# Attention and mixture-of-experts layer: TensorE's side tasks moved directly behind the products with the values

**Profiler page.** How to read it: one execution, slowest core, us unless ns; L and a number is a source line. 1 busy time by engine, 2 the same in 40 slices (tenths; PEclk the granted TensorE clock), 3 DMA queues, 4 the chain that set the end, 5 groups by cost and what they waited for, 6 DMA issues and landing times.

```text
span 532.0 us, 8536 instructions
## 1 busy us (share of the span) xinstructions
PE 469.9 (88%) x2806; PEld 149.4 (28%) x2806; DVE 439.5 (83%) x962; ACT 348.1 (65%) x704; POOL 245.0 (46%) x388
## 2 busy tenths in 40 slices
PE   6489988989999989997999979998899979998866
PEld 4122222322233213331232212332232212332342
DVE  6899799989898989899798977979789988962247
ACT  3036788787776667676777667776677668777311
POOL 7669511460457237562358226563332225222552
PEclk9577999999999999999999989999999999999978
DMA  7311001200120002100120002100120000000001
GB/s 253 109 41 57 28 2 57 73 0 4 51 77 1 2 23 86 43 0 23 46 82 2 1 22 65 64 1 1 43 83 26 2 21 1 3 4 21 0 2 38
DMA packets 19636, 19.38 MB, mean 36 GB/s; under 512 B 3845, under 2 KB 17285, under 8 KB 19593
## 3 DMA queue, kind: packets, MB, share of 16 engines
q1 hardware_dynamic: 18632, 18.06, 10.3%
q10 hardware_dynamic: 960, 0.79, 0.4%
HBM read 3.23 MB, written 2.10 MB: 10 GB/s over the span
## 4 chain that ended last, share of the span: by engine, by line
PE 58%; DVE 20%; ACT 11%; POOL 5%; issue 5%; DMA 0%; POOLq 0%; ACTq 0%; DVEq 0%
PE pv_bank L870 18%; PE a_bank L846 12%; DVE neg_max L632 11%; PE d_bank L929 6%; ACT probs L566 5%; PE d_bank L857 4%; ACT prod L554 4%; PE a_bank L929 4%; PE a_bank L896 3%; PE d_bank L916 2%; PE d_bank L925 2%; PE d_bank L900 1%; PE d_bank L931 1%; DVE prod L670 1%; POOL sum L440 1%
## 5 line engine op out<-in xcount | busy, mean ns | idle before, releaser
L632 DVE TENSOR_REDUCE neg_max<-d_bank 128x1 f32<-128x512 f32 x512 | 331.0, 682 | 46.8 <-PE d_bank L857 44.6
L566 ACT ACTIVATE probs<-a_bank 128x512 f32<-128x512 f32 x512 | 278.2, 599 | 89.3 <-PE a_bank L846 88.7
L846 PE MATMUL a_bank<-q_rows,k_rows 64*128 64x512 bf16 x512 | 169.5, 389 | 23.7 <-ACT prod L554 11.4
L857 PE MATMUL d_bank<-k_rows,q_rows 64*128 64x512 bf16 x512 | 175.3, 397 | 9.9 <-DMA k_rows<-qk_parts 8.0
L870 PE MATMUL pv_bank<-probs,v_ones 128*32 128x512 f32 x1024 | 138.2, 612 | 0.0
L440 POOL TENSOR_TENSOR sum<-prod 128x512 f32<-128x512 f32 x29 | 36.9, 1273 | 147.3 <-ACT prod L554 126.6
L846 PEld LDWEIGHTS a_bank<-q_rows,k_rows 64*128 64x128 bf16 x512 | 37.5, 93 | 201.0 <-ACT probs L566 125.6
L857 PEld LDWEIGHTS d_bank<-k_rows,q_rows 64*128 64x128 bf16 x512 | 37.7, 94 | 31.3 <-DVE neg_max L632 21.8
L929 PE MATMUL d_bank<-w_exp,xn_t 128*128 128x512 f32 x82 | 45.2, 633 | 0.0
L670 DVE TENSOR_TENSOR prod<-d_bank,combine_w 128x512 f32<-128x512 f32 x35 | 24.1, 689 | 24.2 <-PE d_bank L931 18.0
L554 ACT ACTIVATE prod<-a_bank,combine_w 128x128 f32<-128x128 f32 x92 | 26.2, 370 | 24.7 <-PE a_bank L931 7.6
(11 more groups left out here) (121 smaller groups left out, 460.0 us busy)
## 6 DMA issues: line engine op xcount, KB each, us to landing
q_rows<-qk_parts SPq DMA_DIRECT2D x96, 64.0 KB, 2.1
k_rows<-qk_parts SPq DMA_DIRECT2D x84, 64.0 KB, 2.1
x_all<-x SPq DMA_DIRECT2D x8, 256.0 KB, 6.2
layer_out<-y SPq DMA_DIRECT2D x7, 256.0 KB, 2.0
k_rows<-qk_parts ACTq DMA_DIRECT2D x12, 64.0 KB, 2.1
w_exp<-experts SPq DMA_DIRECT2D x1, 512.0 KB
q_rows<-max_rows SPq DMA_DIRECT2D x32, 16.0 KB
q_rows<-zero_rows SPq DMA_DIRECT2D x6, 64.0 KB
```

The source lines that it names most:

```text
L566: act.activation(probs[:, a % NPROBS, :], a_tile("st", a)[:, :], ACT.Exp).then_inc(a_done, 1)
L632: V.reduce_max(neg_max[:, n % 2, t, c:c + 1], d_tile("s", u)[:, :], AX_X, negate=True)\
L846: T_.matmul(a_tile("st", a)[:, :], k_rows[b % 2][strip, pair, keys], q_rows[b % 2][strip, pair, :], start=True, stop=True).then_inc(a_fill ...
L857: T_.matmul(d_tile("s", u)[:, :], q_rows[b % 2][strip, pair, queries], k_rows[b % 2][strip, pair, :], start=True, stop=True).then_inc(d_fi ...
```

**Starting point.**

| | before |
|---|---|
| time, median of 3 runs | 535.21 us (533.76 to 537.75) |
| profiled execution: time, span | 533.79 us, 532.0 us |
| PE (TensorE) busy | 469.9 us, 88% |
| DVE (VectorE) busy | 439.5 us, 83% |
| ACT (ScalarE) busy | 348.1 us, 65% |
| POOL (GpSimd) busy | 245.0 us, 46% |
| granted TensorE clock, mean | 0.966 |

**Task.**

```python
HEADS, HEAD = 16, 8
q = split_heads(_tlin(x, w_q, s_q, b_q))            # x @ w.T * s + b
k = split_heads(_tlin(x, w_k, s_k, b_k))
v = split_heads(_tlin(x, w_v, s_v, b_v))
scores = jnp.einsum('bhqd,bhkd->bhqk', q, k) / jnp.sqrt(jnp.float32(HEAD))
ctx = jnp.einsum('bhqk,bhkd->bhqd', softmax(scores), v)
attn = _tlin(merge_heads(ctx), w_o, s_o, b_o)
...
gate_probs = softmax(x @ gate_w.T + gate_b)          # 10 entries, 8 of them true experts
weights, selected = jax.lax.top_k(gate_probs, 2)
expert_out = jnp.einsum('td,edh->teh', x, expert_w) + expert_b
out = jnp.einsum('te,teh->th', combine_w, expert_out)
...
x = x + attention(layernorm(x))
x = x + experts(layernorm(x))
```

**Change tried.** Every task moves to a slot that ends in a product with the values (slot 3 of each four), where TensorE runs it after that product. Before, three of the 22 stood so (slots 23, 27, 47). Six of the sixteen places now hold two tasks, no work is added or taken away. The tasks' order changes as well (the second half of e1 goes from slot 4 to 35), and with it GpSimd's order (the split of the next batch's first maxima, split0, now goes ahead of mix3), and the slots of the second statistics and the gate. In the body after the last, e3a and e3b of the batch before the last go from slot 7 to 30.

```diff
 TASKS = (
-    (1, "e1a", -2, "D"), (4, "e1b", -2, "A"), (6, "ctx1", -1, "D"), (9, "rows1", 0, "A"), (12, "ctx_t", -1, "A"),
-    (14, "v", 1, "D"), (16, "proj", -1, "D"), (20, "xn_t", 2, "A"), (21, "rows2", 0, "A"), (23, "q", 2, "A"),
-    (26, "xn2_t", -1, "A"), (27, "k", 2, "A"), (30, "logits", -1, "D"), (33, "e2a", -2, "D"), (36, "e2b", -2, "D"),
-    (38, "ctx0", 0, "D"), (41, "rows3", 0, "A"), (44, "e3a", -2, "D"), (47, "e3b", -2, "A"), (53, "rows0", 1, "A"),
-    (57, "e0a", -1, "D"), (60, "e0b", -1, "A"),
+    (3, "e1a", -2, "D"), (7, "ctx1", -1, "D"), (11, "rows1", 0, "A"), (11, "ctx_t", -1, "A"), (15, "proj", -1, "D"),
+    (19, "v", 1, "D"), (19, "xn_t", 2, "A"), (23, "rows2", 0, "A"), (23, "q", 2, "A"), (27, "xn2_t", -1, "A"),
+    (27, "k", 2, "A"), (31, "logits", -1, "D"), (35, "e1b", -2, "A"), (39, "rows3", 0, "A"), (39, "ctx0", 0, "D"),
+    (43, "e2a", -2, "D"), (47, "e2b", -2, "D"), (51, "e3a", -2, "D"), (55, "rows0", 1, "A"), (55, "e3b", -2, "A"),
+    (59, "e0a", -1, "D"), (63, "e0b", -1, "A"),
 )
 
-FIRST_BODY = {"xn_t": 42, "q": 45, "k": 48}
+FIRST_BODY = {"xn_t": 42, "q": 45, "k": 48, "v": 14}
 
-LAST_BODY = {"e1a": 1, "e1b": 1, "e2a": 2, "e2b": 2, "e3a": 7, "e3b": 7}
+LAST_BODY = {"e1a": 1, "e1b": 1, "e2a": 2, "e2b": 2, "e3a": 30, "e3b": 30}
...
-STATS2_AT, AGGR2_AT, VAR2_AT = 18, 19, 20
-GATE_AT, GATE_EXP_AT, GATE_ON_AT = 31, 33, 35
-POOL_ORDER = ("split1", "biases", "x_bias", "mix1", "norm", "split2", "norm2", "qsplit", "ksplit", "split3", "mix2",
-              "mix3", "split0", "mix0")
+STATS2_AT, AGGR2_AT, VAR2_AT = 17, 18, 19
+GATE_AT, GATE_EXP_AT, GATE_ON_AT = 32, 34, 36
+POOL_ORDER = ("split1", "biases", "x_bias", "norm", "split2", "norm2", "qsplit", "ksplit", "split3", "mix1", "mix2",
+              "split0", "mix3", "mix0")
```

**After the run.** The kernel now needs 1.0% more time.

The changed kernel took 540.21 us (540.0 to 541.19) beside 534.49 us before: a ratio of 1.010, 95% interval 1.0053 to 1.0147. It became slower by 1%, about a quarter of the step that was forecast.

What follows compares the result with a forecast made beforehand. TensorE, 88% busy, sets the pace, with two consumers close behind. Per batch 3.8 + 2.3 - 1.4 (breaks) - 1.4 (maxima) = +3.3 us, over about seven batches +23, taken as 21: 556 us, range 527 to 575.

Steps and rivals of the forecast that it cites:

- both effects that it set against each other: On TensorE, per batch: savings of 1.4 us (breaks) and 1.4 us (maxima) against added waits of 3.8 and 2.3 us.
- The savings: On TensorE, whole kernel: about 11 us from fewer breaks and 9.7 us of waits for the split maxima.
- fewer breaks between score tiles and full-height work: A task behind a product spares TensorE one 0.07 us break: 19 tasks in 8 batches, about 11 us.
- For the maxima: GpSimd's new order can remove TensorE's 9.7 us of waits for the split maxima, 1.4 us per batch.
- The step that failed: Four score tiles in a row: product 1.30 us after the first instead of 1.06, 16 groups, 3.8 us per batch.
- The second term that failed: ScalarE empties an expert half (1.5 us) before the first exponential, at three places instead of one: 2 to 2.5 us per batch.
- Multiplied by seven batches: About seven batches carry the net +3.3 us each, +23 us, taken as 21; bodies after the last hardly change.

Runs made afterwards that it cites:

- e1, e0: Not a follow-up run: one of the kernel's experts, whose work is a task in two halves; no time of its own.
- e3: Not a follow-up run: the kernel's fourth expert, whose work is a task in two halves; no time of its own.

**Why the prediction was wrong.**

The prediction, 556 us, had the direction right, and both effects that it set against each other were there. It forecast a step of 21 us where 5.7 us were measured (540.21 beside 534.49 us, 1.0%).

**Main cause of the measured outcome.** The change holds two opposite effects of 10 to 20 us. Putting the split of the next batch's first maxima ahead of the last mix on GpSimd, alone in the kernel before, took it from 535.34 to 525.19 us: TensorE's waits of 1.9 us in the middle batches went. Against this stands the place of the tasks: with eight lone tasks of VectorE's ring moved from behind a product into the middle of a group of four score tiles, and all else as changed, the time was 520.51 us instead of 540.21, so their places cost 19.7 us. Behind a product, four score tiles run in a row into a ring of three banks; the fourth waits until the first exponential is over. TensorE's waits for an exponential rose from 3.9 us in the kernel before to 19.1 us, more than the 9.7 us of waits for the maxima that went. That wait was shown in three ways: in the timeline (the fourth tile 1.07 us after the first); by shortening the exponential by 0.22 us, which moved the tile by 0.20 us; and by giving that ring four banks, which cut the score part (the time from a group's first score tile to the next product, without the tasks in between) from 1.39 to 0.53 us in the half batch without tiles for maxima.

The 19.7 us are not the price of that wait alone. With the eight tasks in the middle, TensorE's waits for an exponential fell by 9.8 us, from 19.1 to 9.3, and its waits for ScalarE's work on expert halves by 9.2 us, from 13.9 to 4.7. The latter were there in the kernel before as well (11.4 us). The group behind the second half of the fourth expert (e3), with a task in its middle, had a score part of 1.06 us instead of 2.16. The rest of the change (doubled tasks, the new order, the other places) is the 4.7 us between 525.19 and 520.51 us, a gain; it wasn't taken apart by a run.

**The savings came out near their size, one of them in part by luck.** 1.4 us per batch were forecast for fewer breaks between score tiles and full-height work; products and tasks together fell by 1.44 us (36.25 to 34.81 us). In the kernel before, 0.30 us pass from a score tile's start to a task's and 0.23 us to the next tile's. The page "TensorEngine Tiling (Array Packing)" of the Trainium skill, section "Key Properties", says that a change of tiling mode drains TensorE. The trace agrees, with 0.07 us for such a break. For the maxima 9.7 us were put into the sum and the swap alone gave 10.1 us; but of what it gave in the profiled runs, 7.4 us were these waits and 1.6 us a stretch at lower clock that went with them, which the sum didn't have.

**The step that failed: the score parts of the kernel before.** The prediction took a score part of 1.06 us for all sixteen groups of a batch, from a group without any wait (two tiles, a task, two tiles), and set 1.30 us for four tiles in a row against it, 3.8 us per batch. The score parts of the kernel before add up to 24.39 us, 1.52 us a group; only six of sixteen lay below 1.2 us. The others already waited, for tasks of ScalarE's ring, for VectorE, or (one group, 3.05 us) for the split maxima. The changed kernel's add up to 26.96 us. So they grew by 2.6 us per batch, where 3.8 for the fourth tile + 2.3 for expert halves - 1.4 for the maxima = 4.7 us were forecast. The new group without a task of ScalarE's ring just before it was even undersized (1.39 us measured, 1.30 forecast).

**The second term that failed: expert halves on ScalarE's ring.** Forecast were 4 x 0.37 = 1.5 us of ScalarE's work ahead of the first exponential, newly in front of two groups of three, 2 to 2.5 us per batch. The four instructions overlap and take 1.14 us. And two of the three paid before, not one: the score parts behind the second halves of e3, e0 and e1 were 2.17, 1.98 and 1.17 us before, 2.16, 2.15 and 2.40 us after, +1.4 us. The group behind the second half of e3, in the kernel before:

```profile
244.31 0.38 PE L931 MATMUL a_bank<-eb_rows,ones 128*128 128x512 bf16 x1
244.62 0.39 PE L846 MATMUL a_bank<-q_rows,k_rows 64*128 64x512 bf16 x1
...
245.97 0.39 PE L846 MATMUL a_bank<-q_rows,k_rows 64*128 64x512 bf16 x1 [0.75 <-ACT prod L554]
...
246.78 1.06 PE L870 MATMUL pv_bank<-probs,v_ones 128*32 128x512 f32 x8
```

and in the changed one:

```profile
253.09 0.38 PE L931 MATMUL a_bank<-eb_rows,ones 128*128 128x512 bf16 x1
253.41 0.39 PE L846 MATMUL a_bank<-q_rows,k_rows 64*128 64x512 bf16 x1
...
254.76 0.39 PE L846 MATMUL a_bank<-q_rows,k_rows 64*128 64x512 bf16 x1 [0.75 <-ACT prod L554]
...
255.57 1.06 PE L870 MATMUL pv_bank<-probs,v_ones 128*32 128x512 f32 x8
```

Both wait for 0.75 us, and from first tile to product both take 2.16 us.

**Multiplied by seven batches.** The prediction let seven batches carry the full 3.3 us. The batches were not alike. The first two together gained 1.1 us. The five middle ones lost 3.4 us together (302.85 to 306.23 us); the fifth batch before also held a stretch at lower clock that the changed kernel doesn't have. The last lost 4.2 us, more than any other: in its second half VectorE has no maxima, and the score parts before fell to 0.64 to 0.95 us around most tasks, while in the changed kernel they stayed at 1.39 us, held by ScalarE's ring alone (with four banks in that ring they fell to 0.53 us).

**What to carry to other kernels.**

Before tasks are bunched to save switches, count how many tiles then run in a row and compare that with the banks of each ring: with the three banks here, the fourth tile waited for a full fill and eviction, once per bunch (1.39 us for the bunch instead of 1.06 around a task), and 0.07 us saved per switch didn't pay for it. A task in the middle of a group also gives the consumer time to empty a bank filled just before the group: behind an expert half it took the score part from 2.16 to 1.06 us. Take what a stage costs now as a sum over all its groups, waits included, and not from the cleanest one: a group that already waits has less to lose. When one edit holds several changes of order, each consumer's order (here GpSimd's) deserves a run of its own; here the best part of the change was worth 10 us, and hidden by the rest.

**What the runs showed of the hardware that was not expected.**

An exponential of 256 columns took 388 ns and one of 512 columns 607 ns: 0.86 ns per column and about 0.17 us that doesn't shrink. The page "ScalarE: Activation LUTs" of the Trainium skill, "Rules for kernel authors", budgets about 0.83 ns per element. The trace agrees, with 0.86 ns per column. The same row gives about 0.3 us per instruction, but for one whose bias is a pointer operand; this exponential has none and shows 0.17 us.

Where TensorE waited 1.9 us for the maxima, the next product ran at the lower of its two clock levels in one batch of five, the fifth (in the kernel before with halved exponentials, with waits of up to 2.1 us, in three of five). The chain that ended last in the kernel before, at that place, and the 6 us around it by engine (length, then busy us and count of PE, PEld, DVE, ACT, POOL, then the granted clock, the DMA share and GB/s):

```profile
312.44 1.86 PE pv_bank L870 x8
```

```profile
310.00:316.00 6.00, 4.78 (x22) 1.07 (x23) 3.62 (x9) 2.83 (x6) 0.92 (x5) 0.72 0.14 49
```

The product took 1.86 us instead of 1.06 us, with a granted clock of 0.72 over the 6 us and 0.50 (1.2 GHz) from 312 to 315 us. In the changed kernel, without these waits, no product of the middle batches took that long.
